# One value product per head with the division in token layout, cell sums with the context held, tau heads spread through DRAM

**Profiler page.** How to read it: one execution, slowest core, us unless ns; L and a number is a source line. 1 busy time by engine, 2 the same in 40 slices (tenths; PEclk the granted TensorE clock), 3 DMA queues, 4 the chain that set the end, 5 groups by cost and what they waited for, 6 DMA issues and landing times.

```text
span 220.8 us, 6541 instructions
## 1 busy us (share of the span) xinstructions
PE 194.3 (88%) x2345; PEld 129.7 (59%) x2345; DVE 156.3 (71%) x420; ACT 139.7 (63%) x425; POOL 100.5 (46%) x218
## 2 busy tenths in 40 slices
PE   1879965899986987999999999999999899899982
PEld 1764633453654653367756886776777677676531
DVE  2569999799597341465547796785797678989970
ACT  0422436114947394964774797896896999888552
POOL 7793179862954135525216612622522332413321
PEclk9999999569999999999999999999999999999998
DMA  6650100000000020000400200300300302100000
GB/s 171 181 142 5 49 0 4 0 0 0 4 3 0 3 99 0 0 3 7 142 1 5 96 3 4 119 3 5 123 3 0 122 3 92 33 0 24 28 25 24
DMA packets 11311, 8.43 MB, mean 38 GB/s; under 512 B 2736, under 2 KB 10384, under 8 KB 11280
## 3 DMA queue, kind: packets, MB, share of 16 engines
q1 hardware_dynamic: 10288, 7.98, 11.9%
...
HBM read 6.94 MB, written 1.08 MB: 36 GB/s over the span
## 4 chain that ended last, share of the span: by engine, by line
PE 47%; issue 10%; ACT 9%; POOL 5%; DVE 1%; POOLq 0%; ACTq 0%; DVEq 0%
PE score L639 10%; PE bankPV L853 9%; PE bankY L917 5%; PE bankP L633 4%; ACT dec L567 3%; PE score L651 2%; PE bankP L790 2%; POOL u L346 2%; PE bankY L863 1%; PE bankP L780 1%; PE score L896 1%; PE bankY L935 1%; PE bankY L864 1%; PE score L645 1%; PE bankT L879 1%
## 5 line engine op out<-in xcount | busy, mean ns | idle before, releaser
L1060 DVE TENSOR_REDUCE nm<-score 128x8 f32<-128x1024 f32 x32 | 39.0, 1218 | 10.4 <-PE score L639 10.4
L508 ACT ACTIVATE prob<-score 128x1024 f32<-128x1024 f32 x32 | 32.5, 1019 | 21.1 <-PE score L651 21.0
L639 PE MATMUL score<-km,qf 32*128 32x512 f32 x128 | 35.7, 685 | 2.6 <-ACT prob L508 1.5
L645 PE MATMUL score<-qm,kf 32*128 32x512 f32 x128 | 34.8, 654 | 0.0
L467 ACT ACTIVATE u<-u,db 128x512 f32<-128x512 f32 x16 | 11.0, 716 | 17.6 <-DVE u L1002 17.6
L299 POOL TENSOR_SCALAR km<-kf,mcol 128x512 f32<-128x512 f32 x16 | 12.9, 826 | 17.9 <-DVE kf L1037 14.1
L651 PEld LDWEIGHTS score<-nmT,sel 32*128 32x128 bf16 x256 | 9.9, 94 | 17.3 <-issue 17.1
L853 PE MATMUL bankPV<-prob,vz 128*32 128x128 f32 x512 | 17.3, 276 | 1.1 <-ACT prob L508 1.1
L1001 DVE SCALAR_TENSOR_TENSOR u<-xTp,dw,u 128x512 f32<-128x512 f32 x16 | 14.6, 911 | 4.7 <-POOL u L346 4.7
L633 PE MATMUL bankP<-xTp,wT 128*128 128x512 f32 x36 | 16.8, 602 | 0.9 <-ACT th L473 0.9
L567 ACT ACTIVATE dec<-dec,g 128x128 f32<-128x128 f32 x56 | 17.0, 389 | 0.5 <-POOL dec L393 0.5
...
## 6 DMA issues: line engine op xcount, KB each, us to landing
...
```

What stands on the lines that cost most here:

```text
L508: nc.scalar.activation(prob[:, i % 2, k:k + 2, :].rearrange("p k s -> p (k s)"), sc[:, 512 * k:512 * (k + 2)], ACT.Exp, scale=SQ_SCALE).th ...
L639: ins = mm(sc[:, 512 * k:512 * (k + 1)], qf[r, n, :], km[r, n % (2 * CB)].rearrange("p j s -> p (j s)"), start=True, stop=True)
L645: mm(sc[:, 512 * k:512 * (k + 1)], kf[r, n, :], qm[r, n % (2 * CB)].rearrange("p j s -> p (j s)"), start=True, stop=False)
L1060: nc.vector.tensor_reduce(nm[:, i % 3, J * k:J * (k + 2)], sc[:, 512 * k:512 * (k + 2)].rearrange("p (h s) -> p h s", s=S), AX_X, ALU.max, ...
```

**Starting point.**

| | us |
|---|---|
| time, median of 3 runs | 225.67 (222.96 to 229.11) |
| time of the profiled execution | 222.78 |
| span of the profiled execution | 220.8 |

**Reference program.**

```python
# attention; tau and delta are sigmoids of small convolutions of x
scores = jnp.einsum('bhqd,bhkd->bhqk', Q, K) / sqrt(DK)
scores = scores * tau[..., None] + delta[:, :, None, :]
attn = jax.nn.softmax(scores, axis=-1)
out = jnp.einsum('bhqk,bhkd->bhqd', attn, V)
...
# cell
D = jnp.exp(log_D - max_log_D)
qk = jnp.einsum('bhsd,bhtd->bhst', qh, kh) / math.sqrt(dh)
C = qk * D
normalizer = jnp.maximum(jnp.abs(C.sum(axis=-1, keepdims=True)), jnp.exp(-max_log_D))
Cn = C / (normalizer + eps)
return jnp.einsum('bhst,bhtd->bhsd', Cn, vh)
```

**Modification.** The value product has one 32-column weight block for each pair of heads and parity (vw): 8 value columns of each of two heads and two columns of weights for their denominators. Its result leaves PSUM (pE), is transposed to tokens by rows (pT), divided there (dr, att), transposed back (aT) and evicted (aE) for the output projection. The cell's sums hold the context (128x32 a head) and stream the decayed scores; a column of ones, shifted to the sample's row, sums the denominators; the result is evicted (hE) and transposed (hT). Tau of chunks 1 to 3 is made for the 16 heads in rows, four samples in four strips of 32 partitions, written to DRAM and read back with each head in eight rows (rep). The context's eviction is one instruction for a group. All five lists have a new order.

```diff
+BY_DMA = (1, 2, 3)
...
 PE_ORDER = """
-    tx.0 ab.0 mT.0 mT.1 tx.1 wT.0 wT.1 tx.2 tx.3 K.0 Q.0 cT.0 gw.0 hw.0 K.1 tau.0 cg.0 tau.1 del.0 aa.0 cm.0 ow.0 edT.0 rc.0 aa.1 V.0 nmT.0 cm.1 V.1 v1.2
-    Q.1 v2.2 nmT.1 Q.2 v1.3 del.1 pv.0 tau.2 nmT.2 v2.3 edT.1 pv.1 v1.4 nmT.3 y1.0 v2.4 yT.0 v1.5 nmT.4 pv.2 v2.5 gF.0 pv.3 v1.6 del.2 nmT.5 del.3 MT.0
-    tau.3 K.2 v2.6 edT.2 K.3 v1.7 nmT.6 V.2 y1.1 v2.7 V.3 pv.4 v1.8 gF.1 cT.1 pv.5 v2.8 cm.2 nmT.7 y1.2 qk.0 cm.3 nmT.8 pv.6 v1.9 edT.3 Q.3 v2.9 MT.1
...
+    tx.0 ab.0 mT.0 tx.1 hw.0 mT.1 wT.0 tx.2 wT.1 cT.0 del.0 tau.0 K.0 Q.0 gw.0 tx.3 K.1 cg.0 aa.0 tau.1 cT.1 aa.1 nmT.0 Q.1 v1.2 nmT.1 v1.3 edT.0 V.0 ow.0
+    v2.2 V.1 rc.0 v2.3 del.1 pv.0 nmT.2 K.2 v1.4 edT.1 pv.1 V.2 v2.4 pT.0 nmT.3 cm.0 v1.5 aT.0 nmT.4 cm.1 y1.0 v2.5 yT.0 pv.2 del.2 pv.3 gF.0 v1.6 MT.0
+    tau.2 pT.1 del.3 nmT.5 aT.1 tau.3 y1.1 Q.2 v2.6 Q.3 qk.0 edT.2 pv.4 edT.3 cT.2 hst.0 nmT.6 v1.7 cT.3 hT.0 gF.1 cm.2 v2.7 K.3 v1.8 nmT.7 pv.5 V.3 MT.1
...
 SP_ORDER = """
-    ctx.2 spread.0 ctx.3 spread.1 spread.2 spread.3 store.0 spread.4 store.1 spread.5 store.2 spread.6 store.3 store.4 store.5 store.6 store.7 store.8
+    rep.1 ctx.2 ctx.3 spread.0 rep.2 rep.3 spread.1 spread.2 store.0 spread.3 store.1 spread.4 spread.5 spread.6 store.2 store.3 store.4 store.5 store.6
+    store.7 store.8
 """
...
-        vz = sb("vz", [P, 4 * G, J * VS]); ez = sb("ez", [P, 4 * G, J * VS])
-        rec = sb("rec", [P, 2, S]); att = sb("att", [P, 2, 2, S])
+        vw = sb("vw", [P, 4, H * 32])
+        pvs = sb("pvs", [P, 2, 4 * S]); dn = sb("dn", [P, 2 * H]); att = sb("att", [P, 2, 2 * D]); attT = sb("attT", [P, 2, 2, S])
...
+                elif name == "rep":
+                    k = BY_DMA.index(i)
+                    sp.wait_ge(th_sb, i + 1)
+                    sp.dma_start(ths[i, :].rearrange("(h b s) -> b h s", b=CB, s=S), th8[:, i % 2, :]).then_inc(rep_out, 16)
+                    sp.wait_ge(rep_out, 16 * (k + 1))
+                    if i >= 2:
+                        sp.wait_ge(q_sb, i - 1)
+                    of_head = ths[i, 0:H * CT].rearrange("(h t) -> h t", t=CT)
+                    sp.dma_start(th[:, i % 2, :], of_head.unsqueeze(1).to_broadcast([H, DK, CT])).then_inc(rep_in[k % 2], 16)
...
                 elif name == "zeros":
-                    nc.gpsimd.memset(ctm[:, :, :, DH:CW], 1.0)
-                    nc.gpsimd.memset(vz[:], 0.0)
-                    nc.gpsimd.memset(ez[:], 0.0).then_inc(zeroed, 1)
+                    link(nc.gpsimd.memset(onew[:], 0.0))
+                    nc.gpsimd.memset(onew[:, 32:33], 1.0)
+                    nc.gpsimd.memset(vw[:], 0.0).then_inc(zeroed, 1)
...
                     for n in range(b0, b0 + nb):
-                        o = ez[:, G * (n % 4):G * (n % 4 + 1), :].rearrange("p g (j c) -> p g j c", c=VS)[:, :, :, 0:DK]
-                        e = ed[:, n].rearrange("p (g j) -> p g j", j=J)
-                        ins = nc.gpsimd.tensor_copy(o, e.unsqueeze(3).to_broadcast([P, G, J, DK]))
+                        ins = nc.gpsimd.tensor_copy(vw[:, n % 4].rearrange("p (c x) -> p c x", c=8)[:, :, 16:64:33],
+                                                    ed[:, n].rearrange("p (c j) -> p c j", j=2))
                     ins.then_inc(ez_done, 1)
...
+                    if i in BY_DMA:
+                        k = BY_DMA.index(i)
+                        if k >= 2:
+                            act.wait_ge(rep_in[(k - 2) % 2], 16 * (k // 2))
+                        nc.scalar.activation(th8[:, i % 2, :], place(TAU_BANK[i])[:, 0:S], ACT.Tanh, bias=t2kc[:, 0:1], scale=0.5).then_inc(th_sb, 1)
+                    else:
+                        nc.scalar.activation(th[:, i % 2, :], place(TAU_BANK[i]), ACT.Tanh, bias=t2c[:, 0:1], scale=0.5).then_inc(th_sb, 1)
...
-                    if i == 0:
-                        act.wait_ge(zeroed, 1)
-                    for v in range(nb):
-                        ins = nc.scalar.activation(ctm[:, b0 + v, :, 0:DH],
-                                                   pb[:, YW * v:YW * v + D].rearrange("p (h d) -> p h d", d=DH), ACT.Copy)
-                    ins.then_inc(cm_sb, 1)
+                    nc.scalar.activation(ctm[:, b0:b0 + nb].rearrange("p v h d -> p v (h d)"),
+                                         pb[:, 0:YW * nb].rearrange("p (v c) -> p v c", v=nb)[:, :, 0:D], ACT.Copy).then_inc(cm_sb, 1)
...
-                elif name == "rec":
+                elif name == "pE":
                     b0, nb = GR[i]
                     act.wait_ge(pv_done, b0 + nb)
-                    if i > 0:
-                        act.wait_ge(att_done, i)
-                    r = rec[:, 0:nb, :]
-                    link(nc.scalar.activation(r, pvb[:].rearrange("p (v t s) -> p v t s", v=2, t=2)[:, 0:nb, 1, :], ACT.Ln))
-                    nc.scalar.activation(r, r, ACT.Exp, scale=-1.0).then_inc(rec_done, 1)
+                    if i >= 2:
+                        act.wait_ge(pT_ps, i - 1)
+                    nc.scalar.activation(pvs[:, i % 2, 0:2 * S * nb], pvb[:, 0:2 * S * nb], ACT.Copy).then_inc(pE_done, 1)
+                elif name == "aE":
+                    nb = GR[i][1]
+                    act.wait_ge(aT_ps, i + 1)
+                    if i >= 2:
+                        act.wait_ge(y1_ps, i - 1)
+                    nc.scalar.activation(attT[:, i % 2, 0:nb].rearrange("p v s -> p (v s)"), pvb[:, 0:S * nb], ACT.Copy).then_inc(aE_done, 1)
...
+                elif name == "hE":
+                    w = S * (GR[i][1] + 1)
+                    act.wait_ge(hst_ps, i + 1)
+                    if i >= 2:
+                        act.wait_ge(hT_ps, i - 1)
+                    nc.scalar.activation(hTs[:, i % 2, 0:w], yb[:, 0:w], ACT.Copy).then_inc(hE_done, 1)
...
+                    nb = GR[i][1]
+                    act.wait_ge(hT_ps, i + 1)
...
                         act.wait_ge(na_done, i - 1)
-                    nc.scalar.activation(ha[:, i % 2, 0:w], hs[:, i % 2, 0:w, DH], ACT.Abs).then_inc(ha_done, 1)
+                    nc.scalar.activation(ha[:, i % 2, 0:NH * nb].rearrange("p (h v) -> p h v", v=nb),
+                                         yb[:, S * nb:S * (nb + 1)].rearrange("p (h x) -> p h x", h=NH)[:, :, 0:nb], ACT.Abs)
+                    nc.scalar.activation(hs[:, i % 2, 0:nb].rearrange("p v c -> p (v c)"), yb[:, 0:S * nb], ACT.Copy).then_inc(hs_done, 1)
...
+                    if i in BY_DMA:
+                        for j in range(2):
+                            for b in range(CB):
+                                ins = mm(place(TAU_BANK[i])[32 * b:32 * (b + 1), 0:S], t2k[:, j, :], u[:, 0, i % 2, j, S * b:S * (b + 1)],
+                                         start=(j == 0), stop=(j == 1))
+                    for j in range(2 if i not in BY_DMA else 0):
                         ins = mm(place(TAU_BANK[i]), t2w[:, j, :], u[:, 0, i % 2, j, :], start=(j == 0), stop=(j == 1))
...
-                    for t, w in enumerate((vz, ez)):
-                        o = 2 * S * v + S * t
-                        for j in range(J):
-                            for k in range(G):
-                                ins = mm(pvb[32 * k:32 * (k + 1), o:o + S], w[:, G * (i % 4) + k, 32 * j:32 * (j + 1)],
-                                         prob[:, i % 2, k, S * j:S * (j + 1)], start=(j == 0), stop=(j == J - 1))
+                    for t in range(2):
+                        for j in range(2):
+                            for c in range(4):
+                                h = 8 * t + 2 * c + j
+                                ins = mm(pvb[32 * c:32 * (c + 1), 2 * S * v + S * t:2 * S * v + S * (t + 1)], vw[:, i % 4, 32 * h:32 * (h + 1)],
+                                         prob[:, i % 2, h // J, S * (h % J):S * (h % J + 1)], start=(j == 0), stop=(j == 1))
                     ins.then_inc(pv_done, 1)
-                    held["PV"] = (att_done, p + 1)
+                    held["PV"] = (aE_done, p + 1)
+                elif name == "pT":
+                    pe.wait_ge(pE_done, i + 1)
+                    for k in range(2 * GR[i][1]):
+                        ins = nc.tensor.transpose(pvb[:, S * k:S * (k + 1)], pvs[:, i % 2, S * k:S * (k + 1)], ident[:])
+                    ins.then_inc(pT_ps, 1)
+                elif name == "aT":
+                    pe.wait_ge(att_done, i + 1)
+                    for v in range(GR[i][1]):
+                        ins = nc.tensor.transpose(pvb[:, S * v:S * (v + 1)], att[:, i % 2, D * v:D * (v + 1)], ident[:])
+                    ins.then_inc(aT_ps, 1)
                 elif name == "y1":
                     b0, nb = GR[i]
-                    pe.wait_ge(att_done, i + 1)
+                    pe.wait_ge(aE_done, i + 1)
                     pe.wait_ge(resid, b0 // CB + 1)
...
-                        ins = mm(yb[:, YW * v:YW * (v + 1)], att[:, i % 2, v, :], woC[:], start=False, stop=True)
```

(94 more changed lines are left out.)

44 lines of the change are left out of this document (12 added, 32 removed).

**Outcome.** Run time went down by 4.4%.

| | us |
|---|---|
| time, median of 4 runs | 214.34 (213.80 to 215.59) |
| kernel before, beside it, median of 4 runs | 227.39 (222.96 to 234.22) |
| ratio after to before | 0.9564, 95% interval 0.9436 to 0.9691 |
| profiled execution, time and span | 213.80 and 211.8 (before: 222.78 and 220.8) |

The kernel is 4.4% faster, by 3.1 to 5.6%. In some executions any kernel here takes some per cent longer, so the ratio and all that follows rest on undisturbed executions alone, given by their mean, with their number.

What follows compares the result with a forecast made beforehand. TensorE was taken to limit the middle: 16 - 6 + 4 gave 14 us less work, 10 counted because ScalarE limits next, minus 2 us for a longer end, leaving 8 us: about 217 us, 8 times in 10 between 207 and 227 us.

Steps and rivals of the forecast that it cites:

- TensorE's sum, 14 us less: TensorE's work over the kernel: 16 us less for value products, 6 more for transposes, 4 less for cell sums.
- One sample's product and denominators: Value product on TensorE: 1.96 us for two runs of matmuls, about 1.0 us less a sample, 16 us in all.
- The transposes of a group's context: Context to token layout and back on TensorE: 48 new transposes, about 6 us more.
- A group's cell sums: Cell sums on TensorE: 1.93 us become about 1.0 us plus three transposes, 0.5 us less a group, 4 us in all.
- ScalarE becomes the next limit: ScalarE, 84% busy mid-program, gets 5 us more and limits next, so 10 of TensorE's 14 us count.
- Its evictions: ScalarE's new evictions: three a group, of 0.6 us at most, about 12 us in all.
- The way to the end gets longer by 2 us: After the last value product: extra transposes, evictions and their waits add some 2 us.
- The rival: Score steps starve, none of TensorE's saving is kept, about 231 us; slower by over 2% was given 0.12.
- Tau's round trip through DRAM: Ahead of the queries; in the rival it helps starve the score steps; no size of its own.
- the longer chain of each group: Each group's steps; in the rival the longer chain helps starve the score steps; no size of its own.
- The premise: TensorE is the limit in the middle, busy 29.36 of 30 us from 150 to 180 us; the change removes work there.

**Why the prediction was right, and where its steps were not.**

**The outcome and its cause.** Forecast were 217 us (207 to 227) against 225.67 us; measured were 214.34 us and a ratio of 0.956. The gain comes from the new value product inside lists that are arranged for it, and neither alone brought it in the placings tried: with the old product put back into the changed kernel it took 229.0 us, with the new product alone put into the old lists 248.45 us, with the old operations in the new lists 236.1 us, and with both 214.3 us, where the kernel before takes 226.4 us in the mean. TensorE's work is the main part of it: from the first value product to the end of the last, at full clock in all three, the kernel before took 130.9 us, the changed kernel 118.3 us, and the changed kernel with each value product issued twice, 16 us more of TensorE, 128.6 us. On the whole time, 221.65 us in one execution, that doubling cost 7.3 us. The granted clock may be another part: the changed kernel spends 7.5 us at half clock, the kernel before 17.8 us, and by the spread of the kernel before (0.43 us lost for each us at half clock) this would be 4.4 of the 12.1 us between the means. That share is an estimate and is not shown: no run sets the clock alone, the two profiled executions had 10.2 and 12.4 us at half clock and were still 9.0 us apart, and the changed kernel's own executions took 213.6 to 213.8 us with 10.2 us at half clock and 214.9 and 215.6 us with 3.4 us.

**TensorE's sum, 14 us less, was about 4 us too high.** One sample's product and denominators took 1.08 instead of 1.96 us, so 14 us in all and not 16. The transposes of a group's context took 0.66 and 0.44 us from start to end, but the next operation starts before they end; counted from start to start (0.49 us for the first four) they come to 6 to 7 us in all, about as estimated. A group's cell sums took 1.08 + 0.55 instead of 1.93 us, so 0.3 us a group and 2.4 us in all, not 4; counted from start to start it is nearer 3 us. That is 10 to 11 us less work, and between the first and the last value product TensorE was busy 114.35 instead of 123.60 us, 9.3 us less. Yet this stretch got 12.6 us shorter: the new lists also closed gaps (TensorE busy 28.96 of the 30 us from 60 to 90 us, where it had been busy 24.33 us).

**"ScalarE becomes the next limit" failed.** Its evictions were sized well (12.2 us for about 12), and the times of its instructions add up to 4.9 us more (162.1 instead of 157.2 us), as forecast, though tau's tanh shrank (2.0 to 1.1 us). But they overlap more, and its busy time rose by 1.4 us only, from 139.7 to 141.1 us. And it had room: with 4.8 us more work on ScalarE the changed kernel took 215.1 us in the mean of two executions, 0.7 us more, within the spread.

**"The way to the end gets longer by 2 us" was mis-sized.** It got 8.8 us longer, from 33.0 to 41.8 us behind the last value product. That product now comes earlier in the lists, with the linear layer of six groups still to come instead of five. And there TensorE waits on ScalarE's eight exponentials (dec, 172.43 to 174.86 us) and the y1T behind them, after which its clock is at half; ScalarE's timeline, TensorE's, and its stretch in the changed kernel:

```profile
172.43 2.43 ACT L583 ACTIVATE dec<-dec,g 128x128 f32<-128x128 f32 x8
```

```profile
175.26 0.56 PE L916 MATMUL bankT<-nlf,triu 128*128 128x4 f32 x2 [1.94 <-ACT y1T L559]
...
177.10 1.08 PE L956 MATMUL bankY<-xt,ctm 128*32 128x128 f32 x16
```

```profile
173.00:188.00 15.00, 12.66 (x124) 8.62 (x122) 11.02 (x38) 10.83 (x44) 4.28 (x8) 0.67 0.05 16
```

The cell sums' first half takes 1.08 us here, against 0.64 us at full clock.

**The early part was not in the sum.** The first value product begins 5.2 us earlier, and the granted clock stays full from 38 to 48 us, where the kernel before had it at half. With matmuls filled into the early gaps of the kernel before, the half clock there was gone and that product began 2.3 us earlier. How much of the 5.2 us belongs to the change is open. Two variants that are the changed kernel up to that product, the one with each value product twice and the one with more ScalarE work, began it at 58.1 and 57.5 us in their profiled executions, with a granted clock of 0.66 from 38 to 48 us. And the old operations in the new lists began it at 54.5 us at full clock, so in that execution the order alone did not give it.

**The rival did not come.** Tau's round trip through DRAM starved nothing: VectorE's step that takes tau in waited 0.0 us for it, where it had waited 2.8 us for tau's tanh in the kernel before. Nor did the longer chain of each group: before the first products of the scores TensorE was idle for 2.9 us in all, where it had been for 2.6 us.

**The premise failed in the old lists.** The forecast took TensorE's work as a sum to be subtracted. With 11.7 us of it taken out of the kernel before, every step and list kept, the time rose to 231.7 us, and TensorE was at half clock for 38.5 us, in the trace right behind gaps late in the span. The forecast's time came out near in part by luck, because misses met: the end 6.8 us longer than thought, the middle 2.6 us and the start 5.2 us shorter.

What the cells and tau bring by themselves was not run. By their rows the cells save 0.3 us of TensorE a group, 2.4 us in all.
